# Attention and a ternary feed-forward on eight cores: score matmuls in pairs, the bound through the PE array, and later waits

## The edit

The `nrm` halves are no longer swapped by DMA: the product of the two maxima is rounded to bf16, a matmul with a 128x128 tile of 1/64 spreads its sum to all partitions, and DVE copies it out. In the second stage two units' scores are emitted back to back, then twice the credit is pulled, then two units' `pv`. The projections of the first stage are paced to its end. The waits for `edge` move from the transposed attention tile to the first normalised tile; that tile waits for the last QKV matmul alone. The down matmuls wait for their own block of `hT` only; `acc` is folded to 256 columns before the float32 matmuls; some deferred operations come later.

```diff
--- before.py
+++ after.py
@@ -206,6 +206,8 @@
     blk_np[0:64, 0:64] = 1.0
     blk_np[64:128, 64:128] = 1.0
     blk_h = nc.inline_tensor(blk_np.astype(bf), "blk")
+    o64_h = nc.inline_tensor(np.full((128, 128), 1.0 / 64.0, np.float32)
+                             .astype(bf), "o64")
     onef_h = nc.inline_tensor(np.ones((128, 128), np.float32), "onef")
     pw_h = nc.inline_tensor(np.tile(np.array([[0.5, -0.5, -1.0]],
                                              np.float32), (128, 1)), "pw")
@@ -219,6 +221,7 @@
     idn = sb(ctx, "idn_s", [128, 128], BF16)
     tri = sb(ctx, "tri_s", [128, 128], BF16)
     blk = sb(ctx, "blk_s", [128, 128], BF16)
+    o64 = sb(ctx, "o64_s", [128, 128], BF16)
     onef = sb(ctx, "onef_s", [128, 128], F32)
     pw = sb(ctx, "pw_s", [128, 3], F32)
 
@@ -229,6 +232,7 @@
     thr = sb(ctx, "thr", [128, 8], F32)
     bias = sb(ctx, "bias", [128, 64], F32)
     nrm = sb(ctx, "nrm", [128, 4, 4], F32)
+    nrb = sb(ctx, "nrb", [128, 4, 2], BF16)
     kmx = sb(ctx, "kmx", [128, 64], F32)
     rec = sb(ctx, "rec", [128, 2, 8], F32)
     st = sb(ctx, "st", [128, 4, 24], F32)
@@ -236,7 +240,7 @@
     rr = sb(ctx, "rr", [128, 2, 8], F32)
     kt = sb(ctx, "kt", [128, 4, S], BF16)
     vs = sb(ctx, "vs", [128, 4, NT, 130], BF16)
-    NPB = 4
+    NPB = 5
     pb = sb(ctx, "pb", [128, NPB, 2, 512], BF16)
     qs = sb(ctx, "qs", [128, 2, G2, 512], BF16)
     atto = sb(ctx, "atto", [128, 4, D], BF16)
@@ -291,11 +295,11 @@
 
     T, V, A, G, Y = (Lane(n) for n in ("t", "v", "a", "g", "y"))
     rings = {n: Ring(n, k) for n, k in dict(
-        c=1, x=16, wq=6, qst=2, ast=2, wr=3, wter=2, sw=8, qs=2, att=1, wo=2,
+        c=1, x=16, wq=6, qst=2, ast=2, wr=3, wter=2, qs=2, att=1, wo=2,
         w8=8, xr=4, out=4).items()}
 
 
-    for dst, src in ((idn, idn_h), (tri, tri_h), (blk, blk_h),
+    for dst, src in ((idn, idn_h), (tri, tri_h), (blk, blk_h), (o64, o64_h),
                      (onef, onef_h), (pw, pw_h)):
         ctok = Y.dma(rings["c"], dst[:], src[:])
 
@@ -440,21 +444,23 @@
                       kmx[:, col - 1:col], nrm[:, i, 0:1])
             V.after(V.done())
             return
-        V.put("tensor_mul", nrm[:, i, 2:3], nrm[:, i, 1:2],
+        V.put("tensor_mul", nrb[:, i, 0:1], nrm[:, i, 1:2],
               kmx[:, col:col + 1])
         both = V.done()
-        Y.after(both)
-        swapped = [Y.dma(rings["sw"], nrm[64:128, i, 3:4], nrm[0:64, i, 2:3]),
-                   Y.dma(rings["sw"], nrm[0:64, i, 3:4], nrm[64:128, i, 2:3])]
-        work.defer(6, lambda: bound(p, c, i, swapped))
-
-    def bound(p, c, i, swapped):
+        work.defer(4, lambda: bound(p, c, i, both))
+
+    def bound(p, c, i, both):
 
         col = p * NCH + c
-        G.after(*swapped, ctok)
-        G.put("tensor_tensor", nrm[:, i, 2:3], nrm[:, i, 2:3], nrm[:, i, 3:4],
-              ALU.add)
-        G.after(G.done())
+        k, bank = banks.take()
+        T.after(both, banks.free[k])
+        T.put("matmul", bank[:, 0:1], o64[:], nrb[:, i, 0:1], start=True,
+              stop=True)
+        V.after(T.done())
+        V.put("tensor_copy", nrm[:, i, 2:3], bank[:, 0:1])
+        tok = V.done()
+        banks.give(k, tok)
+        G.after(tok, ctok)
         G.put("tensor_tensor", nrm[:, i, 3:4], nrm[:, i, 2:3], pw[:, 0:1],
               ALU.pow)
         G.after(G.done())
@@ -683,7 +689,7 @@
     work.add(*[qkv(*x) for x in fill])
     work.total = len(fill) * QKV_NS
     full = sum(4 * c + 2.5 for c in range(NCH))
-    to_do = G1 * full - 12.0 + 7.5
+    to_do = G1 * full + 6.5
     for p in range(G1):
         for c in range(NCH):
             while (p, c) not in b_tok:
@@ -728,7 +734,7 @@
             rings["w8"], dst,
             wup8_h[:, 8192 * (2 + q):8192 * (3 + q)])
     edge = [(ln.name, ln.count) for ln in (T, V, A, G)]
-    for name in ("qst", "ast", "sw"):
+    for name in ("qst", "ast"):
         edge += rings[name].newest()
 
     xr_tok, out_tok = {}, {}
@@ -763,7 +769,7 @@
             aT_tok[4 * c + tt] = evict(
                 k, tq, aT[:, :, 128 * tt:128 * tt + 128],
                 mmb[k][:, 0:1024].rearrange("p (c n) -> p c n", n=128),
-                proj_end.get(4 * c + tt - 4), *edge)
+                proj_end.get(4 * c + tt - 4), w_last[7])
             yield 8 * MM128
 
         return [tile(tt) for tt in range(4)]
@@ -810,7 +816,7 @@
         tok = G.done()
 
         def normed():
-            V.after(tok, xn_read.get(i - 2))
+            V.after(tok, xn_read.get(i - 2), *edge)
             V.put("tensor_scalar", xn[:, i % 2], y, s[:, 12:13], s[:, 19:20],
                   ALU.subtract, ALU.mult)
             xn_tok[i] = V.done()
@@ -819,7 +825,7 @@
                   ALU.subtract, ALU.mult)
             x1_tok[i] = V.done()
 
-        work.defer(3, normed)
+        work.defer(6, normed)
 
     def xn_trans(i):
         while i not in xn_tok:
@@ -861,6 +867,11 @@
                 V.after(V.done())
                 V.put("tensor_tensor", acc[:], acc[:], hsq[:], ALU.add)
             acc_tok[s] = V.done()
+            if g == 15:
+                V.after(acc_tok[s])
+                V.put("tensor_tensor", acc[:, 0:256], acc[:, 0:256],
+                      acc[:, 256:512], ALU.add)
+                acc_tok[s] = V.done()
             if g == 0:
                 while pend:
                     emit_pv()
@@ -871,10 +882,8 @@
         k, bank = banks.take()
         T.after(banks.free[k], acc_tok[s])
         for t in range(2):
-            for b in range(2):
-                T.put("matmul", bank[:, t:t + 1],
-                      acc[:, 256 * b + 128 * t:256 * b + 128 * t + 128],
-                      onef[:, 0:1], start=(b == 0), stop=(b == 1))
+            T.put("matmul", bank[:, t:t + 1], acc[:, 128 * t:128 * t + 128],
+                  onef[:, 0:1], start=True, stop=True)
         tq = acc_read[s] = T.done()
         r = rr[:, s % 2]
         V.after(tq)
@@ -899,8 +908,9 @@
         stats = []
         for h in range(2):
             k, bank = banks.take()
-            T.after(banks.free[k], gelu_tok[s, 15])
+            T.after(banks.free[k])
             for fb in range(NFB):
+                T.after(gelu_tok[s, fb // 2])
                 if h == 0 or fb == 0:
                     T.after(w8l_tok[1, fb // 8])
                 T.put("matmul", bank[:],
@@ -938,10 +948,10 @@
                                y)
             load_x_rows(i + 4)
 
-        work.defer(2, normed)
+        work.defer(4, normed)
 
     for s in range(2, 19):
-        gens, total = [], 0.0
+        gens, last, total = [], [], 0.0
         half = s - 2
         prev = s - 3
         trans = []
@@ -964,17 +974,22 @@
             gens.append(woven(down(2 * prev + 1), 5, *trans))
             total += 64 * MM512
         else:
-            gens += trans
+            last = trans
         work.add(*gens)
         if s < 16:
             c = s // 2
             units = att_units(range(G1, NP), c)
             m = len(units) // 2
             units = units[:m] if s % 2 == 0 else units[m:]
-            for unit in units:
-                emit_qk(*unit)
-                work.pull(total / len(units))
+            pace = total / len(units)
+            if s == 2:
+                pace *= 2.0
+            for two_units in zip(units[0::2], units[1::2]):
+                for unit in two_units:
+                    emit_qk(*unit)
+                work.pull(2 * pace)
                 drain(LAG)
+            work.add(*last)
             if s % 2 == 1 and c + 2 < NCH:
                 Y.after(("t", T.count))
                 load_q(c + 2)
```

## The program it belongs to

```python
def reference(x, w_qkv, w_out, w_up, w_down):      # x (8, 4096, 1024), float32
    q, k, v = heads(x @ w_qkv)                     # 16 heads of 64
    a = softmax(causal(q @ k.T / 8)) @ v
    x = layernorm(x + a @ w_out)
    t = lambda w: sign(w) * (abs(w) > 0.5 * mean(abs(w)))      # ternary weights
    rms = lambda y: y / (sqrt(mean(y * y)) + 1e-8)
    h = gelu(rms(x) @ t(w_up).T)                   # 4096 wide
    return layernorm(x + rms(h) @ t(w_down).T)
```

## The kernel as it stood

| | |
|---|---|
| median of 3 runs | 2322.59 us (2321.24 to 2323.52) |
| profiled execution | 2323.78 us, span 2322.2 us |
| PE busy | 2186.1 us, 94% |
| ACT, DVE busy | 1372.2 us (59%), 1224.6 us (53%) |
| PE share of the chain that ended last | 83% |
| PE busy in 0-60 us, granted clock | 26.96 us, 0.85 |
| PE busy in 400-1000 us (three stretches of 200) | 183.74, 182.63, 174.75 us |
| ACT busy in 200-400 us | 177.65 us |
| PE busy in 1300-2100 us | 98.8 to 99.5 of each 100 us |
| PE's waits in 0-60 us: for the first x tile, for DVE `qt`, for POOL `sqb` | 14.2, 12.3, 5.9 us |
| the first three `nrm<-nrm` transfers in the chain, at 27, 47 and 60 us | 8.26, 8.10, 7.06 us |
| PE's waits in 960-1100 us for DVE `xn` | 6.5 us, longest 6.2 |
| PE's waits in 1180-2322 us for ACT `hT`, 19 times | 8.8 us |

### Profiler output for the unedited kernel

One profiled execution on the slowest core, in us unless ns is written; L12 is line 12 of the kernel. 1 busy time (PEld: TensorE's weight loads), 2 busy tenths in 40 slices (PEclk: granted clock), 3 DMA queues, 4 the chain that ended last, 5 costly groups with the idle time before them and its releaser, 6 DMA issues.

```text
span 2322.2 us, 54633 instructions; the slowest of 8 cores (2310.0 to 2322.2 us)
## 1 busy us (share of the span) xinstructions
PE 2186.1 (94%) x21250; PEld 1344.4 (58%) x21250; DVE 1224.6 (53%) x2020; ACT 1372.2 (59%) x1436; POOL 354.5 (15%) x638
## 2 busy tenths in 40 slices
PE   4899999899899999799999999999999999999998
PEld 2555555555455555466556656656656656667555
DVE  2455655577777433356555645545544535445554
ACT  0478889788788898633344444455565575665101
POOL 3222222223222222100110010000000010100110
PEclk8999999999999999999999999999999999999999
DMA  9135344344545033301101111010010000100100
GB/s 154 30 96 143 119 139 130 116 147 132 158 149 167 18 58 104 133 1 44 49 19 37 38 38 37 19 44 31 19 36 31 27 20 19 49 19 19 37 19 19
DMA packets 88044, 154.72 MB, mean 67 GB/s; under 512 B 37488, under 2 KB 56048, under 8 KB 86768
## 3 DMA queue, kind: packets, MB, share of 16 engines
q1 hardware_dynamic: 80976, 134.45, 18.1%
q0 software_dynamic: 6816, 16.78, 4.6%
HBM read 134.38 MB, written 33.55 MB: 72 GB/s over the span
## 4 chain that ended last, share of the span: by engine, by line
PE 83%; DVE 6%; issue 4%; ACT 3%; DMA 2%; POOL 1%; DVEq 0%; SPq 0%; POOLq 0%; ACTq 0%
PE mm L76 59%; PE sc L76 13%; PE pv L76 10%; ACT pb L76 2%; DMA nrm<-nrm 1%; POOL st L76 1%; DVE yb L76 1%; ACT hT L76 1%; DVE nrm L76 1%; DVE ast L76 1%; DMA xT<-xt 1%; DVE wneg L76 1%; ACT L76 0%; DVE vs L76 0%; DVE qt L76 0%
## 5 line engine op out<-in xcount | busy, mean ns | idle before, releaser
L76 ACT ACTIVATE pb<-sc,bias 128x1024 bf16<-128x1024 f32 (+3 forms) x1152 | 1183.4, 1042 | 484.3 <-PE sc L76 467.7
L76 PEld LDWEIGHTS pv<-vs,pb 128*128 128x128 bf16 x8448 | 391.2, 98 | 229.1 <-issue 55.0
L76 PE MATMUL mm<-wdn,hT 128*128 128x512 fp8e4 x2048 | 501.2, 381 | 16.7 <-ACT hT L76 9.3
L76 PE MATMUL pv<-vs,pb 128*128 128x65 bf16 x8448 | 439.1, 194 | 32.0 <-DVE ast L76 17.0
L76 ACT ACTIVATE hT<-mm 128x512 bf16<-128x512 f32 x256 | 152.8, 597 | 353.7 <-PE mm L76 353.1
L76 PE MATMUL mm<-xT,wq 128*128 128x512 bf16 x1024 | 310.0, 395 | 14.2 <-DMA xT<-xt 14.2
L76 PEld LDWEIGHTS mm<-wdn,hT 128*128 128x128 bf16 x2048 | 176.4, 98 | 240.5 <-issue 74.8
L76 PE MATMUL sc<-qt,kt 64*128 64x512 bf16 (+3 forms) x1440 | 270.7, 372 | 3.8 <-ACT pb L76 3.5
L76 PE MATMUL mm<-xnT,wupa 128*128 128x256 bf16 x2048 | 231.5, 274 | 1.4 <-ACT hT L76 1.3
L76 PEld LDWEIGHTS mm<-xnT,wupa 128*128 128x128 fp8e4 x2048 | 198.3, 98 | 27.6 <-issue 3.3
L76 DVE TENSOR_TENSOR hsq<-hT 128x512 f32<-128x512 bf16 x240 | 166.1, 692 | 56.8 <-ACT hT L76 52.7
(11 more groups left out here) (60 smaller groups left out, 1762.0 us busy)
## 6 DMA issues: line engine op xcount, KB each, us to landing
wr<-w_up SPq DMA_DIRECT2D x64, 512.0 KB, 3.9
wr<-w_down SPq DMA_DIRECT2D x64, 512.0 KB, 3.7
yb<-x SPq DMA_DIRECT2D x32, 512.0 KB, 3.3
out<-yb SPq DMA_DIRECT2D x32, 512.0 KB, 2.6
xT<-xt POOLq DMA_DIRECT2D x16, 512.0 KB, 35.1
wq<-w_qkv POOLq DMA_DIRECT2D x24, 256.0 KB, 7.5
att_s<-ast SPq DMA_DIRECT2D x40, 128.0 KB, 2.6
atto<-att_s SPq DMA_DIRECT2D x8, 640.0 KB, 4.3
```

The lines of the kernel that those rows point to most:

```text
L76: ins = ops[op](*args, **kw)
```

## Measured

Faster: a run takes 2.7% less time than it did.

The changed kernel takes 0.9734 of the time before, 95% interval 0.9715 to 0.9753: 2259.1 to 2261.2 us, about 2260.5, against 2321.9. The median over four timed runs, 2336.35 us, holds two in which the cores of one die ran at a lower clock, and is left aside. The forecast was 2252 us, 2236 to 2276; the saving was 61 us where 70 were forecast.

What follows compares the result with a forecast made beforehand. PE was taken to bound the kernel, busy over 98.8 of each 100 us in the second stage. Terms: 42 - 4 + 7 + 8 + 14 + 14 + 3 - 8 = 76 us, shaded to 71, giving 2252 us, range 2236 to 2276.

Steps and rivals of the forecast that it cites:

- the price: Second stage, PE: each entry into and each exit from the 64-row form costs about 0.10 us.
- The exponential's share: Last chunks: two exponentials of 1.11 us must fit in a pair's 2.7 us; about 4 us given back.
- The pairs' term: Second stage: 210 pairs of units at 0.2 us each, 42 us less.
- The boundary: Between the stages: 7.6 us wait for last stores, about 4 for `xn`, some 3 of half-clock matmuls go; 14 together.
- The start and the bound: Start: of 18 us PE waits around three swaps about 14 go; first stage: 64 extra bound matmuls lose about 8.
- the pace of the projections: First stage: pacing the projections to its end fills a tail bound by ACT, 3 us.
- 8 lost: First stage: 64 extra matmuls and bank uses with a DVE copy, DVE and ACT also loaded; about 8 us lost.
- Fold and finer wait: Folding `acc` halves the float32 matmuls, 16 x 0.45 = 7 us; the finer wait on `hT` removes 8 of 8.8 us.
- the shading: Whole sum: 76 us lowered to 71, since gaps filled at one place open at another.

## Afterwards

### Why the forecast held, and where it was off

**The main cause.** The kernel is bound by PE, and half of the gain comes from the scores standing in pairs: with the units emitted one by one again, and nothing else changed, the kernel took 2291 us instead of 2260.5. Between two other groups a unit's scores force PE to change its form twice. The two score matmuls of a unit use 64 rows each, all others 128. Start to start, one unit's scores took 0.32 us for 0.216 us of columns, two units back to back 0.53 to 0.54; four down matmuls ahead of scores took 0.97 us instead of 0.87; `pv` groups of 8 and 16 ahead of scores took 0.34 and 0.59. So one change of form costs about 0.10 us, and a pair saves one in and one out, 0.19 us, 40 us over 210 pairs. The forecast read the price from the rows before, and that nothing is paid between two units from one place in the first stage where two narrow units stood together by chance. It was right: the pairs saved 31 us with the exponential in the way, and leaving out half of the exponential gave another 11.2 us by the traces, together 41.5, where 42 were forecast. The Trainium skill, TensorEngine Tiling (Array Packing), section Tiling Modes, says that "Changing tiling mode (not just tile) drains the TensorE", and gives no price; this case's traces agree, with 0.10 us for each change and nothing between two units in the same form; that it is a drain that takes the 0.10 us, no run shows.

**The exponential's share was mis-sized.** The forecast gave back 4 us because two exponentials of 1.11 us must fit between pairs. Measured: scores waited 11.8 us for ACT over the second stage, where they had waited 0.4 (2.1 of the 11.8 lie ahead of 1000 us, and the kernel with single units has these too), and with half of the exponential left out the kernel took 2247 us, 13 less. The mean fits (2.2 us of ACT in a pair of 2.7 us), but the matmuls that fill the time between come in groups of four, 0.87 us: where only one group stands between two pairs, PE needs some 2 us a pair, less than the 2.2 of ACT. In the place that was read it waited 0.36 us; the longest such wait from 1300 to 2100 us is 0.9. The error was to reckon with the mean. The pairs' term came to 31 us net, not 38.

**The boundary: the wrong term.** The boundary is the stretch from the first transposed attention tile of the second stage to the first up projection. The forecast counted 14 us there: for moving the wait for the last stores off `aT`, the transposed attention tile, for a wait for `xn`, the normalised rows, and for matmuls at half clock behind them. The whole stretch became 1.2 us shorter (33.4 to 32.2). PE's 7.6 us wait for `aT` fell to 1.1 and a 7.4 us wait for the x rows took its place: their load was issued behind 2 MB of weights and was usable only 11.9 us later. Putting the old wait back changed nothing (2258.8 and 2260.4 us). With the x rows issued first the stretch was 22.5 us and the kernel took about 2252.5, 8 us less than the changed one: over half of the 14 us was there to be had, under another name. The Trainium skill, DMA: Bandwidth & Descriptors, section Queues, rings and completion order, says that the descriptors of a queue are consumed on each DMA engine in ring order; by that rule the x rows wait for the weights ahead of them, and the traces agree (usable 11.9 us after issue behind the 2 MB, 5.2 us ahead of them). The step that failed is the one that took a wait to be worth its length, without asking what would end next: in the trace before, the x loads were issued at 963.5 us, during that wait, and the addition that needs the first of them was itself waiting for it until 976.0:

```profile
963.54 2.75 SPq L76 DMA_DIRECT2D yb<-x  x4
...
971.30 1.89 PE L76 MATMUL mm<-wo,aT 128*128 128x512 bf16 x4
...
976.04 0.69 DVE L76 TENSOR_TENSOR yb<-mm,yb 128x512 f32<-128x512 f32 x1 [4.41 <-DMA yb<-x]
```

In this stretch the change also doubled the share of other work per unit and moved two transpositions behind the units; neither was run by itself.

**The start and the bound: right as a sum.** Before, the swapping DMAs of 7 to 8 us were on the chain while the input loads filled the DMA engines (busy share 0.98 in the first 60 us). With the matmul in their place the first attention tile is stored at 58.9 us instead of 72.9, 14 us earlier, as forecast. The 64 extra matmuls and bank uses cost something later, as forecast too: over the first stage PE now waits 13.9 us in 23 places for DVE's `kt` copy, which is not among its waits before, while its waits for `qt` fell from 18.3 to 10.2. The first stage ended 10.8 us earlier on the slowest cores and 8.6 in the median of the cores, against a forecast of 9, that is 14 for the start, 3 for the pace of the projections and 8 lost. The parts are less sure than the sum. With the DMA swap put back alone the stage ended 5.7 us later on the slowest cores and 2.2 in the median, where 14 less 8 were forecast; what is left, 5.1 to 6.4 us, is more than the 3 of the pacing, which was not run by itself.

**Fold and finer wait: right.** The forecast gave 15 us over 16 tiles. The two parts are half as many float32 matmuls, since the sums of squares are folded first, and a wait of each down matmul for its own block of `hT`, the activated values, only. In the 13 stretches between up projections that hold attention units 41.9 us were saved, 30.3 of them by the pairs; the 11.6 left are 0.9 us for each in the mean (0.0 to 2.0), as forecast. In the traces the float32 matmuls of one sum fell from some 0.9 us to 0.36 to 0.47, and the down matmuls start with no wait (idle before them 16.7 to 0.0 us over the second stage, of which 9.3 was for `hT`). With both put back, together with the earlier normalisations, these 13 stretches took 14.7 us more; the two parts were not run apart from each other.

**The term that was missing: the later normalisations.** The forecast gave them nothing. They brought about 8 us of the 10.3 saved in the two last stretches, which hold no attention. The trace before shows DVE waiting 3 us for POOL's powers, with the copy that frees PE's bank behind it:

```profile
2177.45 0.81 DVE L76 TENSOR_SCALAR xn<-yb,st 128x1024 bf16<-128x1024 f32 x1 [2.97 <-POOL st L76]
...
2179.10 0.68 DVE L76 COPY xnT<-mm 128x1024 bf16<-128x1024 bf16 x1
...
2179.93 1.89 PE L76 MATMUL mm<-wdn,hT 128*128 128x512 fp8e4 x8 [3.22 <-DVE xnT L76]
```

PE lost 3.2 us there and 3.2 us again at 2245 us (6.4 us in 2 waits for `xnT`, a row that the forecast did not use), and some 1.7 us to the clock behind the second (granted 0.76 over 7 us). With the normalisation deferred by six pieces of work instead of three the copy comes first and both waits are gone. Put back, together with the two parts above, the waits returned (6.7 us) and the two stretches took 14.7 us more, over 4 of it by a lower clock than the kernel before had behind the same waits.

The terms of the sum came to 76 us, which the forecast shaded to 71 with no term of its own, since gaps filled at one place open at another. From the 76 go 7 for the exponential and 13 at the boundary, and 8 for the normalisations and 2 for the first stage come on: 66, against 65 between the spans of the two traces and 61 between the times. The slowest cores exaggerate the first stage by 2 us (10.8 against 8.6 in the median of the cores). The time lay in the range since the largest term was read from a row; that the total came so near is in part luck, as an overrated boundary and an overlooked normalisation partly cancelled, and the shading took off 5 us more.

### What to carry to other kernels

Where matmuls that use 64 rows alternate with matmuls that use 128, read the time from start to start in the timeline: a fixed cost at each change shows at once. Grouping pays it less often, as long as the work of the other engine that stands between two groups (here the exponential) fits into the shortest gap and not just the mean one. A wait at a stage's start is worth only the distance to the next one that ends: list every load that the next steps need and when it lands, and issue the one that is needed first ahead of the large ones. On an engine that works in order, an operation that waits for a slow chain costs those behind it; place it where its operands are ready, not where they are first asked for.

### What was not expected of the hardware

In the last stretches PE waits for `xnT` twice in the kernel before and twice in the one with the earlier normalisations put back. Behind these four waits the granted clock over the next 7 us differs: 1.00 behind 3.22 us and 0.76 behind 3.21 us in the kernel before, 0.57 behind 3.21 us and 0.60 behind 3.50 us in the other, where eight matmuls take 3.57 us instead of 1.89, which is the lower level of 1.2 GHz. A wait of 2.02 us in the other kernel's first stretch was followed by 0.53 over 3.6 us. Ahead of all of them PE had been busy nearly all the time at full clock. Which of several like waits costs the clock could not be told from the traces; it makes a wait of 3.2 us worth between 3 and 6 us. At the start of the second stage the changed kernel's clock fell to half, 1.2 GHz (granted 0.50 from 964 to 968 us), behind a wait of 7.4 us.
